# Attention between two expert layers: score units alternating with halves of turned scores, weighing last in a step, a second projection buffer

**Profile.** One profiled execution on the slowest core, in us unless ns is written; L12 is line 12 of the kernel. 1 busy time (PEld: TensorE's weight loads), 2 busy tenths in 40 slices (PEclk: granted clock), 3 DMA queues, 4 the chain that ended last, 5 costly groups with the idle time before them and its releaser, 6 DMA issues.

```text
span 6569.3 us, 112633 instructions
## 1 busy us (share of the span) xinstructions
PE 5576.7 (85%) x35660; PEld 3154.4 (48%) x35660; DVE 4600.6 (70%) x14349; ACT 3230.0 (49%) x4421; POOL 2855.6 (43%) x2837
## 2 busy tenths in 40 slices
PE   5579994589989899898998989989899999399992
PEld 5468883233434434344343443434434444288871
DVE  7645553467777777777777777777777786455674
ACT  1134442255556555565555655556555566244430
POOL 6710003554463744636446364563654422200266
PEclk9999997689999999999999999999999999699996
DMA  5533332333333333333333333343332321333486
GB/s 173 164 98 105 105 105 87 100 103 89 101 113 89 115 95 98 116 90 111 97 95 117 90 110 100 94 120 89 108 101 88 100 79 50 97 105 105 145 261 213
DMA packets 549954, 725.42 MB, mean 110 GB/s; under 512 B 97922, under 2 KB 465668, under 8 KB 549380
## 3 DMA queue, kind: packets, MB, share of 16 engines
q1 hardware_dynamic: 500228, 583.93, 29.9%
q0 software_dynamic: 49152, 134.28, 6.4%
HBM read 424.53 MB, written 293.34 MB: 109 GB/s over the span
## 4 chain that ended last, share of the span: by engine, by line
PE 62%; POOL 16%; DVE 15%; issue 4%; ACT 1%; DMA 1%; SPq 1%; POOLq 0%; DVEq 0%
PE psum L1204 13%; PE psum L374 11%; PE psum L1055 10%; PE psum L1065 8%; PE psum L391 5%; DVE at_mx L1316 4%; POOL xs L657 4%; DVE at_qs L1394 2%; PE psum L1068 2%; PE psum L1112 2%; POOL at_xT L1439 2%; PE psum L363 2%; PE psum L382 2%; PE psum L1181 2%; DVE at_Sd L1311 1%
## 5 line engine op out<-in xcount | busy, mean ns | idle before, releaser
L1264 ACT ACTIVATE at_P<-psum 128x1024 f32<-128x1024 f32 x2048 | 2061.8, 1024 | 1581.0 <-PE psum L1068 1570.0
L1316 DVE TENSOR_REDUCE at_mx<-psum 128x4 f32<-128x512 f32 x3584 | 2222.5, 681 | 373.8 <-PE psum L1055 372.3
L1055 PE MATMUL psum<-at_kst,at_qst 96*128 96x128 bf16 (+3 forms) x7168 | 1399.0, 298 | 408.3 <-DVE at_mx L1316 186.0
L1055 PEld LDWEIGHTS psum<-at_kst,at_qst 96*128 96x128 bf16 x7168 | 545.2, 99 | 1366.2 <-DVE at_mx L1316 642.7
L1065 PE MATMUL psum<-at_qst,at_kst 99*128 99x512 bf16 (+3 forms) x5120 | 1145.1, 322 | 3.6 <-ACT at_OF L1257 3.6
L1204 PE MATMUL psum<-at_P,at_V 128*17 128x512 f32 x8192 | 1131.6, 625 | 0.0
L1530 POOL TENSOR_TENSOR at_Sd<-at_Sd,at_m 128x1024 f32<-128x1024 f32 x256 | 482.0, 1896 | 918.0 <-DVE at_m L1325 917.2
L1065 PEld LDWEIGHTS psum<-at_qst,at_kst 99*128 99x128 bf16 x5120 | 477.5, 100 | 279.5 <-issue 19.1
L1068 PE MATMUL psum<-at_ident,at_Sd 128*128 128x128 f32 x2048 | 570.0, 278 | 0.0
L669 POOL DMA_INDIRECT m2Y<-ys,m2yi x256 | 247.1, 965 | 673.9 <-issue 626.6
L1311 DVE CUSTOM_DVE_ANT_0 at_Sd<-psum,at_Dm 128x128 f32<-128x128 f32 x2048 | 442.5, 285 | 36.0 <-PE psum L1055 35.5
(11 more groups left out here) (246 smaller groups left out, 7858.3 us busy)
## 6 DMA issues: line engine op xcount, KB each, us to landing
parts<-at_pt SPq DMA_DIRECT2D x768, 128.0 KB
at_qst<-parts SPq DMA_DIRECT2D x1536, 64.0 KB
at_kst<-parts SPq DMA_DIRECT2D x256, 192.0 KB
m2X<-xs SPq DMA_DIRECT2D x272, 128.0 KB, 2.1
ys<-m2X SPq DMA_DIRECT2D x272, 128.0 KB
m1X<-xs SPq DMA_DIRECT2D x264, 128.0 KB, 2.0
ys<-m1X SPq DMA_DIRECT2D x264, 128.0 KB
at_kst<-parts SPq DMA_DIRECT2D x256, 128.0 KB
```

The costliest lines, as they stand in the source:

```text
L1055: ins = e.matmul(bank[(z + u) % 3][:, col - 512 * u:col - 512 * u + ln], self.qst[0:96, s, side, 128 * t:128 * t + 128], self.kst[0:96, s, ...
L1264: e.activation(self.P[:, i % NP, :], slot[a % 2], ACT.Exp).then_inc(self.taken.sem, 1)
L1316: e.tensor_reduce(self.mx[:, p % 2, hh, 8 * o + 4 * u:8 * o + 4 * u + 4], of, op=ALU.max, axis=AX.X).then_inc(self.s_read.sem, 1)
```

**Starting point.**

| What | Value |
|---|---|
| Measured time, median of 3 (range) | 6568.31 us (6563.73 to 6570.5) |
| Profiled execution: time, span | 6571.25 us, 6569.3 us |
| TensorE matmul busy | 5576.7 us (85%) |
| VectorE busy | 4600.6 us (70%) |
| ScalarE busy | 3230.0 us (49%) |
| GpSimd busy | 2855.6 us (43%) |
| Chain that ended last | TensorE 62%, GpSimd 16%, VectorE 15%, issue 4% |
| Mean granted TensorE clock | 0.94 |

**Task.**

```python
x = x + 0.5 * ffn(layernorm(x))     # 8 experts, top 2 of a router, SiLU-gated
x = x + attn(layernorm(x))
x = x + 0.5 * ffn(layernorm(x))     # x is 16 x 1024 x 256

# attn, 16 heads of 16
q = x @ W_q
latent = (x @ W_k + x @ W_v) @ W_down_kv           # 64 wide
k, v = latent @ W_up_k, latent @ W_up_v
scores = q @ k.T / 16 * exp(-0.01 * abs(t_q - t_k))
out = softmax(scores) @ v @ W_o
```

**Modification.** Four things are done. A step's score units alternate with halves of the turned units: score, half, score, half, for each head, where two score units came ahead of a whole turned unit. The weighing moves in the list from behind the step's score maximum to behind all other units of the step; with it a pair's normalisation comes one step later. `qs` has two buffers, used in turn by the projections. In the router's order the picks (`r_pick`) and placements (`r_place`), both on GpSimd, each come one step later than before behind their predecessors.

```diff
@@ -699,7 +699,7 @@
         self.P, self.Sd = sb("P", [128, NP, S]), sb("Sd", [128, 4, 8, 128])
         self.V = sb("V", [128, 2, 8, H, 17])
         self.XR, self.xT, self.lat = sb("XR", [128, 8, D]), sb("xT", [128, 2, S]), sb("lat", [DL, S])
-        self.qs = sb("qs", [128, 2, 512])
+        self.qs = sb("qs", [128, 2, 2, 512])
         self.pt = sb("pt", [128, 2, 3, 2, 512], BF16)
         self.OT, self.OF = sb("OT", [128, 2, 8, D]), sb("OF", [128, 2, 512])
         self.Ou = sb("Ou", [128, 2, 512])
@@ -799,11 +799,6 @@
             if score and z % 8 == 7:
                 yield ("max", score[0])
                 yield ("sub", 2 * score[0] + 1)
-            if 0 < s <= 8 * NPAIR:
-                wp, wk = divmod(s - 1, 8)
-                yield ("W", wp, wk)
-                if wk == 7:
-                    late.append((wp, self.norm_order(wp)))
             if after and after[0][0] <= s:
                 split = after.pop(0)[1]
                 yield from (("mturn", split), ("sub", 2 * split))
@@ -828,6 +823,11 @@
                         yield item
                         if item[0] == "project" and item[2] == 3:
                             begun.add(item[1])
+            if 0 < s <= 8 * NPAIR:
+                wp, wk = divmod(s - 1, 8)
+                yield ("W", wp, wk)
+                if wk == 7:
+                    late.append((wp, self.norm_order(wp)))
         for _p, items in late:
             for item in items:
                 if item:
@@ -891,7 +891,7 @@
             yield from (None, ("out", b, t2), None, ("store", b, t2), None, None, None, None)
     def route_order(self, b, t2):
-        for kind, n in (("r_stats", 1), ("r_newton", 1), ("r_center", 2), ("r_turn", 3), ("r_logits", 2), ("r_pick", 1), ("r_rank", 3), ("r_place", 1)):
+        for kind, n in (("r_stats", 1), ("r_newton", 1), ("r_center", 2), ("r_turn", 3), ("r_logits", 2), ("r_pick", 2), ("r_rank", 3), ("r_place", 2)):
             yield from (*[None] * n, (kind, b, t2))
     def number(self):
@@ -1045,27 +1045,26 @@
         w.wait_ge(*self.loaded.at(240))
         w.wait_ge(*self.w_ready.at(2))
-        def scores(n, o, z):
+        def scores(n, o, u, z):
             s = n % (2 * NS)
             w.wait_ge(*self.stacked[n // 2 % NS].at(288 * (n // 2 // NS + 1)))
-            for u in range(2):
-                w.wait_ge(*self.s_read.at(z + u - 2))
-                for col, t, key, ln, side in self.score_pieces(o):
-                    if col // 512 == u:
-                        ins = e.matmul(bank[(z + u) % 3][:, col - 512 * u:col - 512 * u + ln], self.qst[0:96, s, side, 128 * t:128 * t + 128],
-                                       self.kst[0:96, s, 1 - side, key:key + ln], start=True, stop=True)
-                ins.then_inc(self.s_filled.sem, 1)
-
-        def turned(p, kb, hh):
+            w.wait_ge(*self.s_read.at(z - 2))
+            for col, t, key, ln, side in self.score_pieces(o):
+                if col // 512 == u:
+                    ins = e.matmul(bank[z % 3][:, col - 512 * u:col - 512 * u + ln], self.qst[0:96, s, side, 128 * t:128 * t + 128],
+                                   self.kst[0:96, s, 1 - side, key:key + ln], start=True, stop=True)
+            ins.then_inc(self.s_filled.sem, 1)
+
+        def turned(p, kb, hh, qh):
             s, a = (2 * p + hh) % (2 * NS), self.unit["T", p, kb, hh]
             w.wait_ge(*self.m_rows[p % NS].at(64 * (p // NS + 1)))
             w.wait_ge(*self.taken.at(a - 1))
-            for qh in range(2):
-                for q0, ln, side in self.turned_pieces(kb, qh):
-                    e.matmul(slot[a % 2][:, q0:q0 + ln], self.kst[0:99, s, side, 128 * kb:128 * kb + 128],
-                             self.qst[0:99, s, 1 - side, q0:q0 + ln], start=True, stop=True)
-            w.wait_ge(*self.shifted.at(2 * p + 2 - hh))
-            e.transpose(slot[a % 2][:, 128 * kb:128 * kb + 128], self.Sd[:, (2 * p + hh) % 4, kb, :], self.ident[:]).then_inc(self.filled.sem, 1)
+            for q0, ln, side in self.turned_pieces(kb, qh):
+                e.matmul(slot[a % 2][:, q0:q0 + ln], self.kst[0:99, s, side, 128 * kb:128 * kb + 128],
+                         self.qst[0:99, s, 1 - side, q0:q0 + ln], start=True, stop=True)
+            if qh == 1:
+                w.wait_ge(*self.shifted.at(2 * p + 2 - hh))
+                e.transpose(slot[a % 2][:, 128 * kb:128 * kb + 128], self.Sd[:, (2 * p + hh) % 4, kb, :], self.ident[:]).then_inc(self.filled.sem, 1)
         z = 0
         for item in self.plan:
             kind, *at = item
@@ -1185,11 +1184,12 @@
             if kind == "step":
                 score, turn = at
                 for hh in range(2):
-                    if score:
-                        scores(2 * score[0] + hh, score[1], z + 2 * hh)
-                    if turn:
-                        turned(*turn, 1 - hh)
-                z += 4 if score else 0
+                    for u in range(2):
+                        if score:
+                            scores(2 * score[0] + hh, score[1], u, z)
+                            z += 1
+                        if turn:
+                            turned(*turn, 1 - hh, u)
             if kind == "W":
                 p, kb = at
                 b = p // 8
@@ -1238,7 +1238,7 @@
                 j = 8 * b + i
                 w.wait_ge(*(self.part_lo.at(2 * j + 1) if c else self.s_taken("project", b, i)))
                 w.wait_ge(*self.parts_out[j % 2].at(96 * (j // 2)))
-                e.activation(self.pt[:, j % 2, c], self.qs[:], ACT.Copy).then_inc(self.part_hi.sem, 1)
+                e.activation(self.pt[:, j % 2, c], self.qs[:, i % 2], ACT.Copy).then_inc(self.part_hi.sem, 1)
             if kind == "values":
                 b, t2 = at
                 if b >= 2:
@@ -1389,9 +1389,9 @@
                 of, ch = bank[z % 3], i % 2
                 z += 1
                 w.wait_ge(*self.s_filled.at(z))
-                w.wait_ge(*self.part_lo.at(2 * (8 * b + i)))
+                w.wait_ge(*self.part_lo.at(2 * (8 * b + i - 1)))
                 for v in range(2):
-                    ins = e.tensor_tensor(self.qs[:, v], of, self.decay[:, v, 512 * ch:512 * ch + 512], ALU.mult)
+                    ins = e.tensor_tensor(self.qs[:, i % 2, v], of, self.decay[:, v, 512 * ch:512 * ch + 512], ALU.mult)
                 ins.then_inc(self.s_read.sem, 1)
             if kind == "norm":
                 p = at[0]
@@ -1424,7 +1424,7 @@
     def gpsimd(self, e, w, own):
         fence(w, self.begin)
-        qs, pt = self.qs, self.pt
+        pt = self.pt
         w.wait_ge(*self.loaded.at(240))
         w.wait_ge(*own.end(e.memset(self.half[:], -0.5)))
         for kind, *at in self.plan:
@@ -1474,7 +1474,7 @@
                 b, i, c = at
                 j = 8 * b + i
                 w.wait_ge(*self.part_hi.at(2 * j + c + 1))
-                e.tensor_tensor(pt[:, j % 2, 2] if c else qs[:], qs[:], pt[:, j % 2, c], ALU.subtract).then_inc(self.part_lo.sem, 1)
+                e.tensor_tensor(pt[:, j % 2, 2] if c else self.qs[:, i % 2], self.qs[:, i % 2], pt[:, j % 2, c], ALU.subtract).then_inc(self.part_lo.sem, 1)
             if kind == "r_newton":
                 b, t2 = at
                 u = 4 * b + t2
```

**Predicted.** The prediction took TensorE to bound the stretch where the change acts. Its terms, 85 + 65 + 60 + 18 = 228 us, gave 6340 us; with 30 us left for waits that only move, 6370, range 6270 to 6490.

**Outcome.** The kernel now needs 2.2% less time.

The changed kernel takes 6421.67 us (median of 8 runs, 6416.69 to 6427.1); the kernel before took 6569.4 us beside it. The ratio is 0.9775, with a 95% interval of 0.9764 to 0.9785: 148 us less, where 198 had been forecast (6568.3 - 6370). The time lies inside the range.

What follows compares the result with a forecast made beforehand.

Steps and rivals of the forecast that it cites:

- 30 us for waits that only move: Whole kernel: 30 us added back to the summed time of 6340 us, for waits that only move, giving 6370.
- TensorE bounds the steps, and order is what can win: In the changed stretch TensorE is busy 912.67 and 905.22 of 1000 us; only its idle, half-speed time and opening can be won.
- 85 us from the maxima reads: Steps, 4000 us window: half of the 167.7 us that TensorE's score matmuls wait for VectorE to read score banks goes.
- 65 us from the projection reads: Steps, 4000 us window: second buffer and order together remove about 65 of 98.1 us of TensorE's waits for projection reads.
- 60 us from the clock: Steps: half speed costs TensorE about 35 us per 1000, 140 in all; 60 us of it comes back.
- 18 us at the opening: Opening: with two buffers, projections start an estimated 5.4 us apart instead of 7.97, so seven rounds win 18 us.
- GpSimd's later picks priced at nothing: Router items on GpSimd: the later picks only keep its queue moving, so they were given 0 us.

**Why the prediction was right on the direction and the range, and where it missed.**

The main cause of the 148 us: TensorE's score matmuls wait less for VectorE to empty the three score banks, 110 us for 371 between the first and the last turned score. That stretch took 4174.5 us (1249.1 to 5423.6) for 4313.7 (1260.6 to 5574.3). Each of three parts of the change was run alone against a kernel before of 6572.1 us: the weighing behind the other units gave 129 us, the alternation 73, the second buffer 44. They don't add up to the whole.

Much of what was won came back as two new waits of TensorE, once per batch each: for GpSimd to centre the rows of the next batch (130.2 us for 15.4), and for the turned maxima, which go through memory (68.0 us). So TensorE's idle time in the stretch fell by 41 us only (396.7 to 355.9). The other 98 us lie in the time that it counts as busy, 3918.3 and 3820.1 us for the same matmuls. That goes with the weighing's place: 3862.0 us with it moved alone, 3915.6 with everything but that.

The forecast was 6370 us, the sum of four gains less 30 us for waits that only move. That 6421.67 lies in its range is partly luck: more bank waits went than it had (262 us for 150), and far more came back than the 30.

**TensorE bounds the steps, and order is what can win.** Right. An undisturbed step with nothing else in it takes about 2.97 us in both traces, as these lines of TensorE's timelines show, before and after:

```profile
2814.94 0.61 PE L1055 MATMUL psum<-at_kst,at_qst 96*128 96x512 bf16 x3
...
2817.92 0.48 PE L1122 MATMUL psum<-at_wuv,at_lat 64*128 64x256 f32 x1
```

```profile
2792.30 0.39 PE L1054 MATMUL psum<-at_kst,at_qst 96*128 96x512 bf16 x1
...
2795.26 0.39 PE L1054 MATMUL psum<-at_kst,at_qst 96*128 96x512 bf16 x1
```

From the first score unit to what follows the weighing, 2.98 and 2.96 us: the alternation doesn't shorten an undisturbed step. Of all steps that hold no other matmuls, the middle one took 3.43 us before and 2.96 after. So what was won lies in the steps that hold other units, and in those that met the banks such units had just filled.

**85 us from the maxima reads and 65 us from the projection reads.** The mechanism was right; the first term was near, the second too small. Over the whole stretch the wait for VectorE to take maxima out of a bank fell by 80 us (173.1 to 93.5) and the wait for it to read projections by 101 (116.8 to 16.1). The second took buffer and order together: it was 80.3 us with the buffer alone, 133.0 with the weighing moved alone and 145.7 with the alternation alone. The waits behind the diagonal block and the turned maxima, 60.2 and 21.1 us, went almost wholly and had not been counted.

**60 us from the clock.** About half of it came. The granted clock of the stretch is 0.96 before and after; the trace's clock records put 341 us of it at the lower level (1.2 GHz) before and 343 after. But more of that time now falls on stops: TensorE was busy in 277 us of it before and in 215 after. An estimate from these two: 31 us won, half of the 62 us of work that moved to the upper level. The rest of the 98 us of busy time, some 67, may be stops too short to show, since the ends of matmuls are modelled; that is not shown.

The clock gave no more because stops of up to 9.3 us took the place of those that went: behind one of 8.60 us, eight transposes took 1.94 us at a granted clock of 0.50, and eight us later 1.09 us at 1.00. The Trainium skill, "TensorE: Matmul & The Clock Gate" (HAM oscillation), describes a matmul kernel in which each wait for the next transfer puts TensorE back to half rate; the trace agrees, with a wait for GpSimd in its place.

**18 us at the opening, from eight projections 5.4 us apart instead of 7.97.** The size was off: the first turned score started 11.5 us earlier. From the third on, the projections came alternately 5.4 to 5.6 and 7.8 to 8.4 us apart, because one of the two buffers of split parts must first be stored: ScalarE's cast waited for that store as its timeline says, here on the third projection:

```profile
1147.72 1.06 ACT L1241 ACTIVATE at_pt<-at_qs 128x1024 bf16<-128x1024 f32 x1 [4.07 <-DMA parts<-at_pt]
```

**GpSimd's later picks priced at nothing.** This step failed. With everything but the later picks and placements the kernel took 6373.9 us: they cost 48 us. They free GpSimd from waiting for VectorE's ranks and logits (10 us of such waits with them, 333 without), but none of that showed in the time. What they do is put a placement, four scatters, ahead of the centring that TensorE's next batch waits for, and that wait grew from 76.6 to 130.2 us.

**What no term of the sum had: moving the weighing also delays the normalisation.** The prediction gave this delay no price. A pair's last weighing now stands behind the point of the list where late work is taken up, so its normalisation, and with it the output and all router items, come a step later. With the normalisation in its old step, and nothing else different from the change (the later picks kept), the kernel took 6304.7 us: 117 us were lost to that. The centring wait fell from 130.2 to 62.9 us, the maxima's from 68.0 to 52.9, the bank waits from 110 to 67; why the bank waits fell is open. So the weighing's place itself is worth more than the result shows: the whole change without it took 6453.4 us, 149 us above the 6304.7 and only 32 above the changed kernel. The 30 us that the prediction held back for waits that only move were far too few: the two new waits alone took 183.

The Trainium skill, "PSUM — Partial Sum Buffer" (Engine vs sequencer instructions), says that GpSimd's queue is strictly first in, first out. The trace agrees: the centring of a batch needs the Newton result, its rows' scale; with that ready at 2723.4 us, the queue first spent 7.9 us on router items.

Open: 62.9 and 52.9 us of the waits for centring and maxima are left in the kernel of 6304.7 us; how much of them a further shift would give back wasn't tried, nor the early picks and the early normalisation together, so whether 48 and 117 us add up isn't known. The maxima's wait goes with the second buffer: it was at most 0.2 us with the weighing moved alone or the alternation alone, 9.2 with the buffer alone, and 39.6 with buffer, alternation and later picks. What in the buffer brings it wasn't tested.

**What to carry to other kernels.**

When several engines follow one list, moving an item moves everything that hangs on its completion in the list: check on every in-order engine which items now stand ahead of the ones that the bound engine needs soon. Put long bank users in front of a matmul block that doesn't need the banks, so that their reads are covered by it. An engine that is about half busy can still stop the bound engine once per batch, by 7.9 us of unurgent work at the wrong place; freeing it of waits is worth nothing unless those waits reach the bound engine.

**What the runs showed of the hardware that was not expected.**

Four scatters issued by GpSimd cost it 5.0 us of its queue (2723.86 to 2728.83), 1.27 to 1.41 us from one start to the next, though each is only 0.96 to 1.11 us busy. Storing the maxima and reading them back cost, in the one place shown, 4.51 us from the issue of the store (2682.33) to the issue of the loads (2686.84). Between 1500 and 5500 us SyncE waited 99 times for such a store to land, 176.7 us in all and 4.4 at most.
